# Binary convolution block: four kept pairs convolved straight from their own signs

**Trace summary.** One profiled execution on the slowest core, in us unless ns is written; L12 is line 12 of the kernel. 1 busy time (PEld: TensorE's weight loads), 2 busy tenths in 40 slices (PEclk: granted clock), 3 DMA queues, 4 the chain that ended last, 5 costly groups with the idle time before them and its releaser, 6 DMA issues.

```text
span 207.7 us, 8218 instructions
## 1 busy us (share of the span) xinstructions
PE 167.5 (81%) x3770; PEld 123.6 (60%) x3770; DVE 176.6 (85%) x314; ACT 161.3 (78%) x118; POOL 47.1 (23%) x42
## 2 busy tenths in 40 slices
PE   0598899969869999999999987968777579858710
PEld 0345686648648999766666655756656358556610
DVE  3699689999768799998998999899999997887950
ACT  2697899978759999999656279989997698968330
POOL 1005775564912300000000001326206001320000
PEclk9999999999999999999999999999999999999975
DMA  6999999999999700000000008999999999999795
GB/s 201 436 384 424 416 324 394 389 366 366 348 354 366 273 3 3 5 3 3 3 3 3 3 6 358 300 390 419 430 415 431 425 410 433 428 419 393 321 407 233
DMA packets 7442, 58.61 MB, mean 282 GB/s; under 512 B 1265, under 2 KB 1265, under 8 KB 4209
## 3 DMA queue, kind: packets, MB, share of 16 engines
q1 hardware_dynamic: 6176, 51.53, 61.9%
q0 software_dynamic: 1152, 6.42, 8.2%
q10 hardware_dynamic: 80, 0.15, 0.3%
HBM read 32.41 MB, written 25.69 MB: 280 GB/s over the span
## 4 chain that ended last, share of the span: by engine, by line
PE 39%; DVE 25%; ACT 13%; DMA 10%; issue 8%; POOL 1%; SPq 1%; DVEq 0%
PE ps L775 39%; DVE x_all L733 6%; DMA out_dram<-x_all 6%; ACT ps L489 5%; DMA x_all<-in_x_dram 4%; ACT signs L363 4%; DVE x_all L712 3%; DVE stats_stage L616 2%; DVE stats_stage L615 2%; DVE sums L515 2%; DVE swapped L533 2%; DVE swapped L532 2%; DVE stats_stage L609 2%; ACT y_kept L461 2%; DVE sums L511 1%
## 5 line engine op out<-in xcount | busy, mean ns | idle before, releaser
L775 PE MATMUL ps<-signs,w_taps 64*64 64x392 bf16 x2592 | 162.1, 328 | 20.2 <-DVE x_all L733 15.1
L775 PEld LDWEIGHTS ps<-signs,w_taps 64*64 64x64 bf16 x2592 | 114.4, 106 | 57.9 <-issue 27.0
L775 PE MATMUL ps<-swapped,w_taps 64*64 64x392 bf16 x1152 | 101.7, 328 | 3.0 <-issue 3.0
L363 ACT ACTIVATE signs<-x_all,neg_total 128x3136 bf16<-128x3136 f32 (+4 forms) x36 | 75.6, 2107 | 13.9 <-PE ps L775 10.7
L775 PEld LDWEIGHTS ps<-swapped,w_taps 64*64 64x64 bf16 x1152 | 65.8, 106 | 7.0 <-issue 2.5
L489 ACT ACTIVATE ps<-ps,shift,scale 128x1568 f32<-128x1568 f32 (+1 forms) x21 | 32.7, 1562 | 13.8 <-PE ps L775 12.5
L733 DVE TENSOR_TENSOR x_all<-x_all,ps 128x1568 f32<-128x1568 f32 (+1 forms) x21 | 35.8, 1710 | 3.6 <-ACT ps L489 3.1
L615 DVE BATCH_NORM_STATS2 stats_stage<-ps 128x6 f32<-128x392 f32 x40 | 22.7, 567 | 6.3 <-PE ps L775 5.7
L609 DVE BATCH_NORM_STATS2 stats_stage<-y_kept 128x6 f32<-128x448 f16 x42 | 23.4, 615 | 1.9 <-ACT y_kept L395 1.8
L616 DVE BATCH_NORM_STATS2 stats_stage<-ps 128x6 f32<-128x392 f32 x40 | 22.3, 556 | 0.0
L387 ACT ACTIVATE x_all<-x_all 128x1456 f32<-128x1456 f32 (+2 forms) x15 | 22.2, 1482 | 0.0
(11 more groups left out here) (64 smaller groups left out, 70.6 us busy)
## 6 DMA issues: line engine op xcount, KB each, us to landing
x_all<-in_x_dram SPq DMA_DIRECT2D x15, 1568.0 KB, 8.7
out_dram<-x_all SPq DMA_DIRECT2D x10, 1568.0 KB, 10.8
out_dram<-x_all SPq DMA_DIRECT2D x12, 784.0 KB, 6.8
x_all<-in_x_dram POOLq DMA_DIRECT2D x8, 784.0 KB, 12.9
x_all<-in_x_dram SPq DMA_DIRECT2D x2, 784.0 KB, 5.3
y_kept<-in_L_conv_w_dram ACTq DMA_DIRECT2D x1, 144.0 KB, 2.8
y_kept<-in_L_conv_w_dram SPq DMA_DIRECT2D x1, 144.0 KB, 3.3
params<-in_L_conv_b_dram SPq DMA_DIRECT2D x2, 0.2 KB, 5.7
```

The lines of the kernel that those rows point to most:

```text
L363: return nc.scalar.activation(signs[:, j, first + 1:end + 1, 1:W + 1], x_pair[:, first * W:end * W].rearrange("p (h w) -> p h w", w=W), AC ...
L775: return nc.tensor.matmul(ps[col:col + C, bank, 0:CHUNK], w_taps[row:row + C, tap, :], rows, start=(tap == 0), stop=(tap == TAPS * TAPS - 1))
```

**Timings so far.**

| | before |
|---|---|
| median of 3 runs, us | 208.21 (207.05 to 211.99) |
| time of the profiled execution, us | 209.51 |
| its span, us | 207.7 |
| PE busy, us | 167.5 (81%) |
| DVE busy, us | 176.6 (85%) |
| ACT busy, us | 161.3 (78%) |
| POOL busy, us | 47.1 (23%) |
| HBM read and written, MB | 32.41 and 25.69 |

**Computes.**

```python
x = x + conv_ref(_gn(x), w, b, gamma, beta)      # _gn: 32 groups of 2 channels, per image

xa = sign_a(x)
wq = quant_weight_W2(w)                          # signs of centred weights, times a mean per output channel
y = conv(xa, wq, 3x3, padding 1) + b
mean = jnp.mean(y, axis=(0, 2, 3), keepdims=True)
var = jnp.var(y, axis=(0, 2, 3), keepdims=True)
y = (y - mean) * rsqrt(var + EPS) * gamma + beta
return relu(y)
```

**Modification.** For pairs 1, 3, 5 and 7 the swapped copy is gone. Their matmuls (`by_halves`) read the signs alone and put an image's upper half of rows on partitions 0 to 63 and its lower half on 64 to 127, side by side with the other image. The statistics of these pairs take eight chunks of 392 instead of seven of 448. The second load of these pairs and their store follow the new layout: two transfers of 64 partitions for each half, rows of 6272 bytes. Pairs 9 and 11 and the second pass keep the swapped copy.

```diff
+    SWAPPED = RING - AGAIN                      # 2
+    x_by_rows = x.rearrange("b c (u h) w -> b u c (h w)", u=2)
+    out_by_rows = out.rearrange("b c (u h) w -> b u c (h w)", u=2)
...
+        def swaps(k):
+            return keeps_conv(k) and k // 2 >= KEEPS - SWAPPED
...
-                store("kept", n, out_pairs[2 * kept_index(n) + 1], kept_x(n), half * HALF if halved else 0,
-                      (half + 1) * HALF)
+                if n < 2:
+                    store("kept", n, out_pairs[2 * kept_index(n) + 1], kept_x(n), half * HALF, (half + 1) * HALF)
+                    return
+                for u in range(2):
+                    sp.dma_start(out_by_rows[2 * (2 * kept_index(n) + 1) + half, u],
+                                 kept_x(n)[u * C:(u + 1) * C, half * HALF:(half + 1) * HALF]).then_inc(kept_stored, 16)
...
-                pool.dma_start(kept_x(n)[:, some], x_pairs[2 * kept_index(n) + 1][:, some]).then_inc(
-                    loaded_again[n - 2][half], 16)
+                for u in range(2):
+                    pool.dma_start(kept_x(n)[u * C:(u + 1) * C, half * HALF:(half + 1) * HALF],
+                                   x_by_rows[2 * (2 * kept_index(n) + 1) + half, u]).then_inc(
+                        loaded_again[n - 2][half], 16)
...
-            sign_rows(1, x_of(1), neg_total[:, 1:2], 0, HALF_ROWS + 1).then_inc(second_signs, 1)
-            sign_rows(1, x_of(1), neg_total[:, 1:2], HALF_ROWS + 1, H).then_inc(signs_ready, 1)
+            new_signs(1)
...
-            dve.wait_ge(second_signs, 1)
-            swap_block(1, 0).then_inc(second_swapped, 1)
-            dve.wait_ge(signs_ready, 2)
-            swap_block(1, 1).then_inc(swapped_all, 1)
...
-            swap_both(3)
...
-                if i < KEEPS:
+                if swaps(k + 1):
                     swap_both(k + 1)
...
+                if not swaps(2 * s + 1):
+                    for c in (2 * g, 2 * g + 1, 2 * g + 4, 2 * g + 5):
+                        nc.vector.bn_stats(stats_at(2 * s + 1, c), y_kept[:, s, c * CHUNK:(c + 1) * CHUNK])
+                    return
...
+            def by_halves(j, g, r):
+                for tap in range(TAPS * TAPS):
+                    first, second = PER_GROUP * g + r, PER_GROUP * g + 2 + r
+                    upper, lower = ROWS * (2 * g + r), HALF_ROWS + ROWS * (2 * g + r)
+                    here = signs[:, j]
+                    tile(0, 0, first, tap, windows(here, 0, upper, tap))
+                    tile(C, 0, second, tap, windows(here, C, upper, tap))
+                    tile(0, C, first, tap, windows(here, 0, lower, tap))
+                    last = tile(C, C, second, tap, windows(here, C, lower, tap))
+                return last
...
-                    elif k == 1:
-                        pe.wait_ge((second_swapped, swapped_all)[g], 1)
-                    elif g == 0 and keeps_conv(k):
-                        pe.wait_ge(swapped_all, k // 2 + 1)
+                    elif g == 0 and swaps(k):
+                        pe.wait_ge(swapped_all, k // 2 + 1 - (KEEPS - SWAPPED))
                     elif g == 0:
                         pe.wait_ge(signs_ready, k + 1)
-                    conv = by_image if k >= PAIRS or keeps_conv(k) else by_rows
+                    conv = by_image if k >= PAIRS or swaps(k) else by_halves if keeps_conv(k) else by_rows
```

More of the change, by code:

```diff
@@ L85, in binary_conv_block @@
     BN = 6
-    STATS = KEEPS * 7 + (PAIRS - KEEPS) * CHUNKS
+    STATS = SWAPPED * 7 + (PAIRS - SWAPPED) * CHUNKS
     SECTIONS = ((0, 3), (3, 7), (7, 11), (11, 15))
@@ L162, in binary_conv_block @@
         first_signs = sem("first_signs")
-        second_signs = sem("second_signs")
-        second_swapped = sem("second_swapped")
         section_done = sem("section_done")
@@ L181, in binary_conv_block @@
         kept_scaled = sem("kept_scaled")
+        kept_stored = sem("kept_stored")
         added_kept = sem("added_kept")
@@ L282, in store_kept @@
                 n, half = KEPT_AT.get(u, (KEEPS, 0))
-                halved = n in (0, 1, KEEPS - 1)
-                if n >= KEEPS or half == 0 and not halved:
+                if n >= KEEPS:
                     return
                 sp.wait_ge(added_kept, parts_before(n + 1) if half else FIRST_HALF if n == 0 else parts_before(n) + 1)
-                store("kept", n, out_pairs[2 * kept_index(n) + 1], kept_x(n), half * HALF if halved else 0,
-                      (half + 1) * HALF)
+                if n < 2:
[4 more added lines that the diff above has]
+                                 kept_x(n)[u * C:(u + 1) * C, half * HALF:(half + 1) * HALF]).then_inc(kept_stored, 16)
             for t in range(STEPS):
@@ L303, in _ @@
                     sp.wait_ge(done, 16)
-            sp.wait_ge(others_stored, 16 * (STEPS - 2 + 1 + KEEPS - 2 + 1))
+            sp.wait_ge(others_stored, 16 * (STEPS - 2 + 1))
+            sp.wait_ge(kept_stored, 16 * 4 * (KEEPS - 2))
         @block.gpsimd
@@ L327, in load_again @@
             def load_again(n, half):
-                some = slice(half * HALF, (half + 1) * HALF)
                 pool.wait_ge(place_stored[n - 2][half], 16)
-                pool.dma_start(kept_x(n)[:, some], x_pairs[2 * kept_index(n) + 1][:, some]).then_inc(
-                    loaded_again[n - 2][half], 16)
+                for u in range(2):
+                    pool.dma_start(kept_x(n)[u * C:(u + 1) * C, half * HALF:(half + 1) * HALF],
+                                   x_by_rows[2 * (2 * kept_index(n) + 1) + half, u]).then_inc(
+                        loaded_again[n - 2][half], 16)
             def scale_kept(n, part):
@@ L394, in keep_conv @@
                 act.wait_ge(conv_done, quarters(k, g))
-                nc.scalar.activation(chunks_of(y_kept[:, s, :], PER_GROUP * g, PER_GROUP),
-                                     banks_of(PER_GROUP * g, PER_GROUP), ACT.Copy).then_inc(banks_free[g], 1)
+                if swaps(k):
+                    to, banks = chunks_of(y_kept[:, s, :], PER_GROUP * g, PER_GROUP), banks_of(PER_GROUP * g, PER_GROUP)
+                else:
+                    to = y_kept[:, s, :].rearrange("p (a c f) -> p a c f", a=2, f=CHUNK)[:, :, 2 * g:2 * g + 2, :]
+                    banks = banks_of(PER_GROUP * g, PER_GROUP).rearrange("p (a c) f -> p a c f", a=2)
+                nc.scalar.activation(to, banks, ACT.Copy).then_inc(banks_free[g], 1)
             act.dma_start(w_in[C:P], w.rearrange("o i h w -> o (i h w)")).then_inc(w_loaded, 16)
@@ L421, in _ @@
             sum_part(1)
-            act.wait_ge(neg_total_ready, 2)
-            sign_rows(1, x_of(1), neg_total[:, 1:2], 0, HALF_ROWS + 1).then_inc(second_signs, 1)
-            sign_rows(1, x_of(1), neg_total[:, 1:2], HALF_ROWS + 1, H).then_inc(signs_ready, 1)
+            new_signs(1)
             sum_part(2)
@@ L549, in entries_before @@
             def entries_before(k):
-                return sum(7 if keeps_conv(q) else CHUNKS for q in range(k))
+                return sum(7 if swaps(q) else CHUNKS for q in range(k))
             early = BN * entries_before(SUMMED)
@@ L715, in half_of_kept @@
                 if n >= 2:
-                    dve.wait_ge(loaded_again[n - 2][half], 16)
+                    dve.wait_ge(loaded_again[n - 2][half], 32)
                 if n == 0:
@@ L825, in _ @@
                         if t == 0 and g == 0:
-                            pe.wait_ge(swapped_all, KEEPS + 1)
+                            pe.wait_ge(swapped_all, SWAPPED + 1)
                             pe.wait_ge(low_swapped, 1)
@@ L830, in _ @@
                         elif t:
-                            pe.wait_ge(swapped_all, KEEPS + t + 1)
-                    elif k == 1:
-                        pe.wait_ge((second_swapped, swapped_all)[g], 1)
-                    elif g == 0 and keeps_conv(k):
-                        pe.wait_ge(swapped_all, k // 2 + 1)
+                            pe.wait_ge(swapped_all, SWAPPED + t + 1)
+                    elif g == 0 and swaps(k):
+                        pe.wait_ge(swapped_all, k // 2 + 1 - (KEEPS - SWAPPED))
                     elif g == 0:
                         pe.wait_ge(signs_ready, k + 1)
-                    conv = by_image if k >= PAIRS or keeps_conv(k) else by_rows
+                    conv = by_image if k >= PAIRS or swaps(k) else by_halves if keeps_conv(k) else by_rows
                     if 2 <= k <= PAIRS and not keeps_conv(k - 1):
```

**Estimate beforehand.** The first pass was taken as bound by TensorE, so idle time removed there shortens it: 208.2 - 4.2 (first pass) + 0.6 (second pass) = 204.6 us, between 201.8 and 208.2.

**Outcome.** Run time went up by 3.3%.

The changed kernel takes 1.033 times the time of the kernel before (95% interval 1.025 to 1.041), about 7 us more; it was forecast 3.6 us faster. Its runs gave a median of 218.05 us (214.75 to 222.98), those of the kernel before 208.68 us. In some executions of every kernel here the core was disturbed and took longer; the ratios leave them out, and the profile of the changed kernel is of such an execution (219.82 us, with a span of 218.0 us, against 214.75 and 216.28 us of the two undisturbed runs), so the size of the loss is taken from the experiments.

What follows compares the result with a forecast made beforehand.

Steps and rivals of the forecast that it cites:

- 4.2 us faster in the first pass: First pass, bound by TensorE: 4.9 us of waits can go without the copies; ScalarE will not follow all, so 4.2 us.
- 0.6 us slower in the second: Second pass: same bytes, earlier start; eight more load issues on GpSimd and three stores in shorter runs cost 0.6 us.
- the stores of the new layout: Second pass: three stores in shorter runs, some 6% more DMA time per MB, within 0.6 us that also covers load issues.
- the queue with short rows: DMA queue of short runs in the profile before: 8.2/6.42 against 61.9/51.53, hinting at some 6% more DMA time per MB.
- The way to end slower: Second pass: 64-partition transfers well below full rate; 12.8 MB at two thirds of 420 GB/s costs 15 us; slower by over 2%: 0.10.
- TensorE's idle stretches of 1.60 and 1.82 us: First pass: waits for the copies of pairs 5 and 7, counted as 1.6 and 1.8 us that can go.
- the 4.9 us that it saw could go: First pass, TensorE's waits without the copies: 0.7 (pair 1's copy) + 0.8 (statistics) + 1.6 + 1.8 (pairs 5 and 7).
- The 0.8 us behind statistics: First pass: TensorE waited 0.8 us for statistics that stood behind pair 1's copy in VectorE's order; counted as able to go.
- The GpSimd issues: Second pass: eight more load issues at 570 ns, one or two ahead of work VectorE waits for; part of 0.6 us.

**Why the prediction was wrong.**

The change was forecast 4.2 us faster in the first pass and 0.6 us slower in the second. It came out about 7 us slower, because its stores of 64 neighbouring partitions made the second pass longer.

**The step that failed: the stores of the new layout were priced by their row length, at a share of 0.6 us.** The prediction took the queue with short rows as a hint at some 6% more DMA time per MB. What the runs showed in its place: the length of the rows costs nothing measurable, the choice of partitions does. In the kernel before, storing pairs 1, 3, 5 and 7 by halves of 128 partitions in rows of 6272 bytes took 0.998 times its time (0.987 to 1.009); in two transfers of 64 neighbouring partitions with the same rows it took 1.036 times (1.027 to 1.045), about 7.5 us; in two transfers of 64 interleaved partitions 1.008 times (0.998 to 1.017). This is the main cause of the outcome: an image's upper half on partitions 0 to 63 and its lower half on 64 to 127 means that a store to one contiguous piece of each channel covers only one half of the partitions. With only these stores changed, the 25.69 MB of the second pass held the 16 DMA engines for 67.4 us with neighbours, 61.7 us interleaved and 61.6 us in the kernel before; from 180 to 190 us 349 GB/s flowed with neighbours and 419 GB/s interleaved, with the engines full in both. The last byte lands 12.4 us after the last addition with neighbours, 6.6 us interleaved and 5.9 us in the kernel before. Why neighbours are dear is not shown: with the partitions a transfer's rows in `out` change too, one image's or both images', and no run parts the two.

The Trainium skill, SBUF — State Buffer, section "Door 1: The DMA port swizzle", has a rule for this: a transfer's bandwidth goes with how many of 16 memory ports its partitions reach, and partitions 0 to 63 reach 8. The direction agrees with the store runs, 349 GB/s with neighbours against 419 GB/s interleaved. By the rates at 1 MiB that the Trainium skill gives there (196 and 328 GB/s), 6.42 MB would cost 13 us more, an estimate from that page; the runs show 7.5 us. To the question of its section "Can I just issue two DMAs to hit both halves?" the Trainium skill answers no, and the run with neighbours agrees: its pairs of transfers, one from each half, stayed dear (1.036). That section of the Trainium skill also says that the only way to all 16 ports is one transfer spanning all 128 partitions; the pairs of interleaved transfers of 64 partitions, as cheap as whole ones within the interval (1.008, 0.998 to 1.017), are against it, and the measurement decides.

**The way to end slower was named, and given one chance in ten.** The prediction's strongest alternative was that transfers of 64 partitions run below the full rate: 12.8 MB at two thirds of it, 219 us. It named the place, with too wide a rule and too large a size: 64 partitions cost when they are neighbours, and not, or at most 1.7%, when they are interleaved. And only the stores, half of those bytes, pay in full: the second loads in 64 neighbouring partitions alone cost 1.006 (1.001 to 1.012). The DMA engines were about 100% busy from 130 to 190 us, so dearer bytes there had little idle time to hide in: with neighbours the stores held the engines 5.8 us longer, and the kernel took 7.5 us more. This chance was set too low.

**The first pass: most of the waits it counted were no waits for a copy.** The prediction took TensorE's idle stretches of 1.60 and 1.82 us as waits for the copies of pairs 5 and 7: 3.4 of the 4.9 us that it saw could go. Both lie inside the convolutions of pairs 4 and 6, which read no copy; pair 5 then began without idle time, 0.8 us after its copy had ended. They ended 1.36 and 1.45 us after a transfer of code had landed, and the changed kernel has five such pauses of 0.34 to 0.71 us from 44 to 70 us, 127 or 128 matmuls apart. With the new convolution and the old loads and stores one of 1.99 us stood where the 1.60 us had been, just before the end of pair 4, with no copy behind it. That these pauses are waits for instructions is read from the traces and not tried. A copy can hold TensorE up: in the run with stores by halves of 128 partitions, whose first pass is the old one, it idled 0.57 and 0.88 us behind those of pairs 5 and 7. The 0.8 us behind statistics stayed, because VectorE, freed of the copy, waited 2.07 us for GpSimd's sums of pair 2 instead. At pair 1 TensorE waited 1.1 us for the signs in the copy's place, because that pair's load landed late and VectorE began its sum at 13.51 instead of 11.82 us; with the old loads and stores the same first pass began it at 11.74 us and had no such wait, so this one belongs to the execution and not to the change.

In all, the last factor of the pass was put out 1.7 us earlier in the changed kernel than in the kernel before, and 2.4 us earlier with the old loads and stores, not 4.2 us. The five kernels whose first pass is the old one put it out at 118.3 to 123.5 us in their traces, so both are less than their own spread. By time, the new convolution with the old loads and stores took 0.993 times the kernel before (0.981 to 1.005): a gain of one or two us is possible and not shown.

**The GpSimd issues** were priced about right, 538 ns each against 570 ns. But issues and stores together were put at 0.6 us, and the second loads by 64 neighbours alone cost 1.3 us.

TensorE's 4.05 us of idle time up to 179.9 us in the changed kernel, behind which the granted clock of the window 180 to 190 us was 0.71 (its levels are 0.5 and 1), does not explain the loss: the kernel before with its stores in 64 neighbouring partitions loses as much, with a granted clock of 1.00 from 160 to 200 us.

**What to carry to other kernels.**

When a layout is changed to save work on an engine, price the transfers that it forces, and price them by which partitions each covers, not by bytes and row length alone; the cheap test is the kernel before with only its transfers changed. Where the DMA engines are full, compare their busy microseconds for the same bytes in that stage: the share of the span was 62% in both kernels and hid 7 us. And before an idle stretch of the busiest engine is put down to a feeder, find out which instructions stand right behind it: two of the stretches counted here stood in the middle of other pairs' matmuls, and removing the copies did not remove the pauses.

**What the runs showed of the hardware that was not expected.**

- Stores of 64 neighbouring partitions are dear, stores of 64 interleaved ones are not: 1.036 against 1.008 times the kernel before, with the same number, size and rows of transfers.
- Loads of 64 neighbouring partitions on GpSimd's queue cost far less than stores of them on SyncE's: 1.006 against 1.036 for the same bytes. Why was not tried; the two differ in direction and in queue.
- Issuing such a store held SyncE's queue for a median of 1895 ns with neighbours, 668 ns interleaved and 332 ns by halves of 128 partitions.
- TensorE's pauses put down to issue in the first pass came 127 or 128 matmuls apart, and each ended 1.2 to 1.6 us after a 16 KB transfer on the queue named instruction had landed.
